# A transformer block on eight cores: table load, output projections and two value tiles placed or split differently

### Which function is being tuned?

```python
# x: (4, 512, 128) f32; D = 128, H = 16 heads of HD = 64, AHD = 1024
x = x + _layernorm(attn(_layernorm(x)))
x = x + _layernorm(ffn(_layernorm(x)))

def attn(x):
    q = ln(x, lnq) @ Wq + bq            # 128 -> 1024, as 16 heads; k and v alike
    scores = q @ k.T / sqrt(128)        # the last key is masked for all queries but the last
    p = softmax(scores + mask)
    h = (p @ v) @ Wo + bo + x           # 1024 -> 128
    return gelu(ln(h, lnm) @ W1 + b1) @ W2 + b2 + h

def ffn(x):                             # ternary weights with scales, 128 -> 512 -> 512 -> 512 -> 128
    h = silu(x @ w1) * (x @ w2)
    return (gelu(gelu(h @ h1) @ h2)) @ w3
```

### Which lines change?

- ScalarE runs a small Identity on a constant right behind its DMA issues, ahead of its wait for the turned z, so its table load stands there.
- Value tiles 2 and 3 (the third and fourth) are made as three products of rounded operands. The first half of Wv is rounded on ScalarE ahead of step 0, and its low part made on GpSimd.
- The first half of the values' product of pair 0 waits for three value tiles and not four. VectorE makes the low part of tile 3 in step 1, behind the first maxima of pair 2, and its high part still in step 0.
- In step 0 the maxima of pair 1 are turned ahead of the keys of pair 2.
- The output projections: pair 0 in step 6 as before, pair 1 at the end of step 6, pair 2 in step 7 between the two halves of the scores, pair 3 in step 8 ahead of the last values' product, pair 4 behind the turning of pair 6's attention, pair 5 behind the turning of pair 7's, and the residual after that.

```diff
--- before.py
+++ after.py
@@ -86,8 +86,8 @@
 V_TILES = [(t, part) for part in range(2) for t in range(KT)]
 V_IN_STEP = {**{i: () for i in range(9)}, 0: (2, 3), 1: (4,), 2: (5,), 3: (6,), 4: (7,)}
 
-V_SPLIT = KT
-V_NEEDED = ((4, 4), (6, 8))
+V_SPLIT = 2
+V_NEEDED = ((3, 4), (6, 8))
 
 
 RING = [("m", 0), ("m", 1), ("v", 0)]
@@ -95,7 +95,7 @@
     RING += [("s", 4 * _j), ("s", 4 * _j + 1)] + ([("v", 1)] if _j == 0 else [])
     RING += [("s", 4 * _j + 2), ("s", 4 * _j + 3)] + [("v", _v) for _v in V_IN_STEP[_j] if _v != 2]
 
-PROJECTED = {6: (0,), 7: (1, 2, 3, 4), 8: (5,)}
+PROJECTED = {6: ((0,), (1,)), 7: ((2,), ()), 8: ((3,), (4,))}
 
 FIRST_LATE = 4 * LAST - 2
 
@@ -139,7 +139,8 @@
         rv, ry = (tensor(n, [P, KT + QT]) for n in ("rv", "ry"))
         zk, zq, zv = tensor("zk", [P, S]), tensor("zq", [P, OWN_TOKENS]), tensor("zv", [P, S])
         zkh, zkl = (tensor(n, [P, S], F32R) for n in ("zkh", "zkl"))
-        zvh, zvl, wvh, wvl = (tensor(n, [P, 512], F32R) for n in ("zvh", "zvl", "wvh", "wvl"))
+        zvh, zvl = (tensor(n, [P, 512], F32R) for n in ("zvh", "zvl"))
+        wvh, wvl = (tensor(n, [P, 2, 512], F32R) for n in ("wvh", "wvl"))
         zqh, zql = (tensor(n, [P, OWN_TOKENS], F32R) for n in ("zqh", "zql"))
 
         val = tensor("val", [P, KT, H, VW], F16)
@@ -304,9 +305,9 @@
                                         start=True, stop=True)
                     else:
                         pe.wait_ge(s["zvl_made"], 1)
-                        pe.wait_ge(s["wvl_made"], 1)
+                        pe.wait_ge(s["wvl_made"], 2 - part)
                         high, low = zvh[:, tile(t)], zvl[:, tile(t)]
-                        ins = split_product(ps[:, st_bank("v", n), :], ((high, wvh[:]), (high, wvl[:]), (low, wvh[:])))
+                        ins = split_product(ps[:, st_bank("v", n), :], ((high, wvh[:, part]), (high, wvl[:, part]), (low, wvh[:, part])))
                     ins.then_inc(s["v_out"], 1)
 
                 def score_maxima(j, t):
@@ -466,16 +467,18 @@
                         keys(i + 2)
                     if is_pair(i + 1) and is_pair(i + 2):
                         score_maxima(i + 1, 1)
+                    if i == LAST:
+                        project(PROJECTED[i][0])
                     if is_pair(i):
                         shifted(i, 1)
                     if i == LAST - 1:
                         score_maxima(LAST, 1)
                         values(i - 1, 1)
-                        project(PROJECTED[i])
+                        project(PROJECTED[i][0])
                     if i == 0:
                         value_tile(2)
+                        turn_maxima(1)
                         keys(2)
-                        turn_maxima(1)
                         value_tile(3)
                     else:
                         for n in V_IN_STEP[i]:
@@ -485,19 +488,21 @@
                     if is_pair(i + 1) and i:
                         turn_maxima(i + 1)
                     if i == PAIRS:
+                        project(PROJECTED[i][0])
                         values(i - 1, 1)
-                        project(PROJECTED[i])
                     if is_pair(i - 2):
                         turn_att(i - 2)
                     if i == LAST:
                         values(i - 1, 0)
-                        project(PROJECTED[i])
+                    if i == LAST - 1 or i == PAIRS:
+                        project(PROJECTED[i][1])
                     if is_pair(i - 1) and i not in (LAST - 1, PAIRS):
                         values(i - 1, 1)
+                turn_att(PAIRS - 1)
+                project((PAIRS - 3,))
                 pe.wait_ge(s["xb_made"], 1)
                 for t in range(QT):
                     pe.matmul(ps[:, KB, tile(t)], ident[:], xb[:, t, :], start=False, stop=False, skip_group_check=True)
-                turn_att(PAIRS - 1)
                 project((PAIRS - 2, PAIRS - 1)).then_inc(s["h_out"], 1)
 
                 keep_warm(NORM_PRODUCTS)
@@ -602,6 +607,8 @@
                 act.wait_ge(s["negp_cleared"], 2)
                 act.dma_start(negp[0:1, :].rearrange("p (h w) -> p h w", h=2)[:, :, QT:QT + 2], a["mask"]).then_inc(s["negp_in"], 16)
 
+                act.wait_ge(s["half_set"], 1)
+                act.activation(warm[:], half[:], ACT.Identity)
                 act.wait_ge(s["vec_in"], 16)
                 act.wait_ge(s["z_turned"], 1)
                 act.activation(zq[:], ps[:, ZT_Q, 0:OWN_TOKENS], ACT.Identity, bias=col("lnq_b"), scale=col("lnq_s"))\
@@ -663,10 +670,11 @@
                 act.activation(zqh[:], zq[:], ACT.Copy).then_inc(s["zqh_made"], 1)
                 weights_hi(0)
                 act.wait_ge(s["wv_in"], 16)
-                act.activation(wvh[:], wv[:, 512:AHD], ACT.Copy).then_inc(s["wvh_made"], 1)
+                act.activation(wvh[:, 1], wv[:, 512:AHD], ACT.Copy).then_inc(s["wvh_made"], 1)
                 queries_in(1)
                 keys_in(1)
                 values_hi(0)
+                act.activation(wvh[:, 0], wv[:, 0:512], ACT.Copy).then_inc(s["wvh_made"], 1)
 
                 for i in STEPS:
                     if is_pair(i):
@@ -754,9 +762,12 @@
                     pool.wait_ge(s[hi_made], 1)
                     pool.tensor_tensor(lo[:], w[:], hi[:].bitcast(F32), ALU.subtract).then_inc(s[lo_made], 1)
                 weights_lo(0)
-                for w, hi, lo, name in ((zv[:], zvh, zvl, "zv"), (wv[:, 512:AHD], wvh, wvl, "wv")):
-                    pool.wait_ge(s[name + "h_made"], 1)
-                    pool.tensor_tensor(lo[:], w, hi[:].bitcast(F32), ALU.subtract).then_inc(s[name + "l_made"], 1)
+                pool.wait_ge(s["zvh_made"], 1)
+                pool.tensor_tensor(zvl[:], zv[:], zvh[:].bitcast(F32), ALU.subtract).then_inc(s["zvl_made"], 1)
+                for n, part in enumerate((1, 0)):
+                    pool.wait_ge(s["wvh_made"], n + 1)
+                    pool.tensor_tensor(wvl[:, part], wv[:, part * 512:part * 512 + 512], wvh[:, part].bitcast(F32), ALU.subtract)\
+                        .then_inc(s["wvl_made"], 1)
 
                 def residual_base(part):
                     shape = [P, QT, D]
@@ -892,13 +903,17 @@
                     dve.tensor_scalar(attT[:, j, :], turned(j), v_scales[:, 1:2], col("bv", j),
                                       ALU.mult, ALU.add).then_inc(s["att_made"], 1)
 
+                def values_hi(n):
+                    dve.wait_ge(s["v_out"], n + 1)
+                    t, part = V_TILES[n]
+                    dve.tensor_scalar(val[:, t, part * 8:part * 8 + 8, 0:HD],
+                                      ps[:, st_bank("v", n), :].rearrange("p (g w) -> p g w", w=HD),
+                                      v_scales[:, 0:1], None, ALU.mult).then_inc(s["v_hi_dve"], 1)
+
                 def values_lo(n):
                     t, part = V_TILES[n]
                     at = val[:, t, part * 8:part * 8 + 8, :]
                     if n == 3:
-                        dve.wait_ge(s["v_out"], n + 1)
-                        dve.tensor_scalar(at[:, :, 0:HD], ps[:, st_bank("v", n), :].rearrange("p (g w) -> p g w", w=HD),
-                                          v_scales[:, 0:1], None, ALU.mult).then_inc(s["v_hi_dve"], 1)
                         dve.wait_ge(s["v_hi_dve"], 1)
                     else:
                         dve.wait_ge(s["v_hi"], n + 1 - (n > 3))
@@ -934,6 +949,8 @@
                             values_lo(n)
                     if is_pair(i + 1):
                         maxima(i + 1, 0)
+                    if i == 1:
+                        values_lo(3)
                     if is_pair(i + 1) and i:
                         queries_lo(i + 1)
                     if is_pair(i + 1):
@@ -950,7 +967,7 @@
                     if i == 0:
                         values_lo(2)
                         keys_lo(2)
-                        values_lo(3)
+                        values_hi(3)
                     if i == LAST:
                         for h in A_B:
                             late_lo(LAST - 1, 1, h)
```

### Where does the old version spend its time?

The page is one execution under the profiler, slowest core; times in us unless marked ns, Lnnn a source line. Parts: engine busy times, 40 slices in busy tenths (PEclk is TensorE's granted clock), DMA queues, the critical chain, the costliest instruction groups (busy, mean ns, idle before and its releaser), DMA issues.

```text
span 104.0 us, 2552 instructions; the slowest of 8 cores (103.1 to 104.0 us)
## 1 busy us (share of the span) xinstructions
PE 92.7 (89%) x985; PEld 71.5 (69%) x985; DVE 78.3 (75%) x169; ACT 64.7 (62%) x108; POOL 50.8 (49%) x60
## 2 busy tenths in 40 slices
PE   4996987997999999999999995999999998999910
PEld 1364435556787898887978974999657457899700
DVE  1556989769789898998989969662488835955862
ACT  0029965889699899878898894993129017463200
POOL 4160399183937959869498792000100222532520
PEclk9999999999999999999999999999999999999965
DMA  0978399979992000000000000000000000000001
GB/s 30 250 178 277 66 402 345 265 218 411 422 407 87 3 0 6 0 0 0 6 0 0 9 0 0 6 0 6 0 0 0 0 0 0 3 6 0 0 6 50
DMA packets 3637, 9.01 MB, mean 87 GB/s; under 512 B 670, under 2 KB 2216, under 8 KB 3624
## 3 DMA queue, kind: packets, MB, share of 16 engines
q1 hardware_dynamic: 3024, 8.65, 25.2%
q10 hardware_dynamic: 600, 0.17, 0.7%
HBM read 5.81 MB, written 0.13 MB: 57 GB/s over the span
## 4 chain that ended last, share of the span: by engine, by line
PE 72%; DVE 12%; issue 6%; ACT 5%; POOL 1%; POOLq 1%; DVEq 0%; ACTq 0%
PE ps L360 11%; PE ps L264 10%; PE ps L430 5%; PE ps L530 5%; PE ps L327 5%; PE ps L387 4%; PE ps L426 4%; PE ps L410 4%; PE ps L389 4%; PE ps L390 4%; DVE negp L867 3%; PE ps L353 3%; DVE p L1036 2%; PE ps L303 2%; PE ps L400 2%
## 5 line engine op out<-in xcount | busy, mean ns | idle before, releaser
L781 POOL TENSOR_TENSOR plo<-p,phi 128x512 f16<-128x512 f32 x26 | 29.7, 1163 | 11.2 <-ACT phi L628 11.2
L867 DVE TENSOR_REDUCE negp<-ps 128x2 f32<-128x1024 f32 x16 | 19.5, 1224 | 4.2 <-PE ps L327 3.5
L619 ACT ACTIVATE p<-ps 128x512 f32<-128x512 f32 x32 | 17.3, 594 | 6.5 <-PE ps L360 4.1
L628 ACT ACTIVATE phi<-p 128x1024 f16<-128x1024 f32 (+1 forms) x17 | 17.1, 1010 | 0.8
L360 PE MATMUL ps<-q,k 64*128 64x256 f32 x192 | 15.3, 281 | 0.8 <-ACT p L619 0.8
L360 PEld LDWEIGHTS ps<-q,k 64*128 64x128 f32 x192 | 14.3, 186 | 1.5 <-ACT p L619 1.0
L387 PE MATMUL ps<-val,phi 128*128 128x65 f16 x128 | 13.2, 193 | 0.7 <-issue 0.7
L389 PE MATMUL ps<-val,phi 128*128 128x64 f16 x128 | 13.1, 194 | 0.0
L390 PE MATMUL ps<-val,plo 128*128 128x65 f16 x128 | 13.1, 192 | 0.0
L387 PEld LDWEIGHTS ps<-val,phi 128*128 128x128 f16 x128 | 11.7, 96 | 1.8 <-issue 1.1
L389 PEld LDWEIGHTS ps<-val,phi 128*128 128x128 f16 x128 | 11.8, 97 | 0.1
(11 more groups left out here) (156 smaller groups left out, 209.7 us busy)
## 6 DMA issues: line engine op xcount, KB each, us to landing
wf<-in_wf SPq DMA_DIRECT2D x3, 768.0 KB, 6.0
wfr<-wf SPq DMA_DIRECT2D x3, 768.0 KB, 12.3
wv<-in_wv SPq DMA_DIRECT2D x1, 512.0 KB, 6.5
wf<-in_wf SPq DMA_DIRECT2D x1, 512.0 KB, 10.1
wo<-in_wo SPq DMA_DIRECT2D x1, 512.0 KB, 11.3
wfr<-wf SPq DMA_DIRECT2D x1, 512.0 KB, 11.1
wqk<-in_wk SPq DMA_DIRECT2D x2, 192.0 KB, 7.1
wqk<-in_wq SPq DMA_DIRECT2D x2, 192.0 KB, 7.1
```

Source lines behind the costliest of these rows:

```text
L619: act.activation(p32[:, c, h, :], ps[:, st_bank("s", n), :], ACT.Exp, scale=1.0 / ROOT)\
L628: act.activation(phi[j % 2][:, c, h, :], p32[:, c, h, :], ACT.Copy).then_inc(s["phi_made"], 1)
L781: pool.tensor_tensor(plo[j % 2][:, c, h, :], p32[:, c, h, :], phi[j % 2][:, c, h, :], ALU.subtract)\
L867: dve.tensor_reduce(negp[:].rearrange("p (h w) -> p h w", h=2)[:, :, t], ps[:, bank:bank + 2, :], AX, ALU.max, negate=True).then_inc(s["ma ...
```

### How long did it take before?

| what | us |
|---|---|
| median of 3 runs | 106.66 |
| the profiled execution's own time | 105.98 |
| its span on the slowest core | 104.0 |
| spans of the 8 cores | 103.1 to 104.0 |
| PE busy | 92.7 (89%) |
| DVE busy | 78.3 (75%) |
| ACT busy | 64.7 (62%) |
| POOL busy | 50.8 (49%) |
| chain that ended last: PE, DVE, issue, ACT | 72%, 12%, 6%, 5% |
| L360, score products: idle before them, released by ACT p L619 | 0.8 |

### What happened to the run time?

Run time went down by 2.4%.

The changed kernel takes 104.13 us (median of 6 runs, 103.58 to 105.38) against 106.5 us for the kernel before (6 runs). The ratio is 0.9755, 95% interval 0.9723 to 0.9787, so the change brings 2.61 us (2.27 to 2.95). The ratios leave disturbed executions out, the medians don't. The forecast was 103.6 us (102.8 to 104.9) and a gain of 3.05 us.

The account below looks back on a forecast made before the run. TensorE was taken to bound the kernel almost throughout, busy 89% of the span. The terms 0.9 + 0.35 + 0.7 + 0.9 + 0.4 - 0.2 = 3.05 us gave 103.6 us, range 102.8 to 104.9.

Parts of the forecast that it names:

- The table load: First stage: ScalarE's 1.28 us load costs nothing ahead of the turned z; VectorE's zk then limits the gain to 0.9 us.
- Two tiles as rounded products: Step 0: three rounded products take 0.69 us against 0.86 for a plain value tile; two tiles give 0.35 us.
- The new rounding: Step 0: it falls into ScalarE's idle time before the first exponential; no size of its own.
- Three tiles asked for: Step 0: the 0.73 us wait before pair 0's values, for the fourth tile's low part, goes; 0.7 in the sum.
- the way to a slower kernel: Later fourth tile holds a bank the next scores need, about 1 us in several steps, 107.0 us; chance of slower 0.02.
- The projections: End: output projections of pairs and the residual fill waits; 0.9 plus 0.4 less 0.2 us in the sum.
- two pairs put into waits: End: one 0.47 us projection before the last shift, one in the wait before the last scores; about 0.9 us.
- ScalarE's wait filled: End: last two pairs take 1.38 us for some 0.93 of work; pair 5 and the residual fill about 0.4.
- taken back: End: VectorE's low parts of the last pair may take back 0.2 us.

### Why was the prediction right, and which terms were mis-sized?

The main cause of the measured 2.61 us (2.27 to 2.95) is that waits at three places were taken off a path on which TensorE is full in between: 0.83 us at the start, 0.97 in step 0 (there with 0.34 of shorter products), 0.9 to 1.0 at the end. Each was measured with its part alone in the kernel. With the values' part alone the stretch from the first exponential to the shift of pair 2 (the instruction that makes what a pair's scores are shifted by) went from 12.69 to 11.72 us. With the projections alone the one from the last shift to the statistics of h went from 11.80 to 10.80. With the table load alone the start, from zk (VectorE's z for the keys) to the shift of pair 0, went from 7.55 to 6.73 us on the three cores that had their weights in time. Steps 3 to 6 take 25.48 us in every kernel, within 0.02, so what is won ahead of them stays won. On a core with its weights in time and without the stop told below, the whole change is 2.8 us (97.26 to 94.47 from the second half of z to the end).

**The table load (forecast 0.9).** The forecast was that the load costs nothing ahead of the turned z, and that zk then sets the keys. Right in mechanism: the load is 1.28 us long in both kernels, it moved from 7.27 us on the slowest core before to 3.71 us on the slowest core after, and the first key product now starts at 7.92 us, right behind the end of zk at 7.79. ("ScalarE: Activation LUTs" of the Trainium skill, section "What ACT_TABLE_LOAD costs", gives about 1283 ns for a load; the trace agrees with that.) Mis-sized was what arrives at the slowest core. The forecast took the weights' loads as in time, and they no longer are on every core. VectorE waited 0.91 us for Wv on the slowest core of the changed kernel, and one more core waited 0.33 us for the first weights and 0.51 for Wv: from zk to the shift of pair 0 they took 7.74 and 7.47 us where six had 6.73. With the table load alone the kernel took 0.37 us less (0 to 0.78).

**Two tiles as rounded products (forecast 0.35).** Right in size, 0.34 for the two, but the second half of it needs the next term. With the rounded products alone the wait ahead of the first values grew from 0.73 to 0.89 us, and 0.16 was left. ("FP8 and Floating Point Precision" of the Trainium skill, section "TensorE Precision Notes", has plain float32 make four passes through the array. The trace agrees roughly: 0.86 us for it against 0.69 for three rounded products is 1.25, where four to three is 1.33.) The new rounding delayed nothing: the first exponential comes 1.89 us behind the shift of pair 0 in both kernels, and TensorE doesn't wait ahead of the third tile.

**Three tiles asked for (forecast 0.7).** The wait of 0.73 us went. With this order alone the first values came 0.79 us earlier, the next pair's shift only 0.63. The 0.16 between is the bank that the later low part holds: the forecast named it only as the way to a slower kernel, about 1 us in several steps, and it was paid once.

**The projections (forecast 0.9 for two pairs put into waits, 0.4 for ScalarE's wait filled, less 0.2 taken back: 1.1).** Right in mechanism, and 1.00 us with them alone. One pair fills the 0.46 us ahead of the last shift, one most of the wait for the exponential ahead of the last scores (0.78 us idle before, 0.13 after), and pair 5 and the residual the wait for ScalarE: the last eight products went from 1.38 to 0.91 us. These three come to 1.4 us (0.45, 0.47 and 0.47), so 0.4 is taken back and not 0.2. Which instruction takes it back isn't shown. That the total is off by only 0.1 is partly luck: what was won came out 0.1 larger than forecast, and what was taken back 0.2 larger.

**What no term had.** TensorE can stand still in step 2, between the shifts of pairs 2 and 3, until an instruction packet has come. Two of the changed kernel's eight cores stood still for 0.81 us between two products that no wait separates, until 2.2 to 2.5 us after a late packet of instructions, and took 1.17 us longer for that step; a third took 0.33 longer. That TensorE waits for this packet is read from timing alone, but from 64 cores of eight kernels: where the packet came 0.5 us or more ahead of the shift of pair 2 the step took at most 0.05 us longer (51 cores), where it came later it took 0.12 to 1.22 longer (13 cores). The stop isn't peculiar to the change. With the projections alone, where step 2 comes no earlier, one core lost 0.40 us, and the kernel before lost 0.12 on one. But it is more frequent where the step comes earlier: 9 of 32 cores against 3 of 16.

The start's late weights and this stop fell on the same two cores of the changed kernel, 0 and 7. They took 96.65 and 96.59 us from the second half of z to the end, where four others took 94.5. They had started first, so the slowest core ended only 0.5 us behind the next (102.4 against 101.9). So of the 3.05 us of the sum 2.8 come out on an undisturbed core, each of the three places some 0.1 us less than forecast. The remaining 0.2 down to the measured 2.61 lie within its interval; these two losses are the likely reason, not a shown one.

"Runtime: NRT & Kernel Launch" of the Trainium skill, section "Instruction fetch mechanics", says that an engine's sequencer fetches 16 KiB blocks by a DMA queue of its own, at a cost that is mostly hidden. The profile's 9 packets with 0.15 MB agree with the block; on the 13 cores the cost was not hidden. In the changed kernel the copies that round the feed-forward weights run at that time. With them spread out, one core of eight still took 0.6 us longer, and the ratio was the same (0.9763), so those copies are not the main thing that holds the packet up. What is, was not found.

### What carries over to other kernels?

Where one engine is full in the middle, waits ahead of and behind that middle add up; look for each wait's last releaser, and for independent work of the same length to put into it. A cheaper operation ahead of a wait that another engine ends is worth nothing until that wait goes: 0.16 us of 0.34 came out here before it went. On many cores the slowest counts, so once a start is shortened, read on every core which load, of data or of instructions, is next in line. And look into the kernel before for a loss that shows up after: the stop for the packet was there already.

### What did the runs show of the hardware that was not expected?

A TensorE that is busy all through can stand still at a place where the only thing late is a packet of instructions: 0.2 to 1.15 us are marked, at one place of step 2, on 9 of 64 profiled cores. In the profile this is an "issue" ahead of a matmul, on five of them in the middle of a group with no wait of the program. The start differs between cores too. The first statistics of x began at 3.1 to 4.3 us. The same warm-up products of TensorE follow each other every 0.43 us at first and every 0.21 us later, and the pace changes anywhere from 4.3 us (core 4 of the kernel before) to after the last of them at 6.1 us (its core 0). Where that is late and x came early, the turned z comes late: by 0.15 to 0.5 us on five cores of these two kernels, by 1.0 and 1.1 us on two with the table load alone.
